# Per-head output products on their own 32-column strips in the second cross-attention of a Perceiver kernel

## The chip, the cores and the metric

The kernel runs on one core of a Trainium2 chip. The metric is the device time of one execution in microseconds (us). Engines: PE is TensorE (matrix products), PEld its weight loads, DVE is VectorE, ACT is ScalarE, POOL is GpSimd, and SP issues DMAs. A number after L is a line of the kernel.

## The reference, cut to what matters

Two layers of a Perceiver run over 32 sequences of 32 tokens with 512 features. Each layer has a cross-attention to a context of 257 rows of 384 features, a self-attention and an expert block. The change touches only the cross-attention of the second layer (16 heads of 32 features):

```python
q = _split_heads(x @ Wq + bq)
k = _split_heads(y @ Wk + bk)
v = _split_heads(y @ Wv + bv)
scores = jnp.einsum('bhqd,bhkd->bhqk', q, k) * scale
weights = jax.nn.softmax(scores, axis=-1)
out = jnp.einsum('bhqk,bhkd->bhqd', weights, v)
out = out.transpose(0, 2, 1, 3).reshape(x.shape[0], x.shape[1], D_ATT)
return out @ Wo + bo
```

All values are float32. The kernel gets near that precision by splitting each operand into a float16 high part and a float16 rest and adding three products: high by high, high by rest, rest by high.

## The kernel before, in words

The kernel is six stages, one after another, with a barrier between them: `latents`, `cross0`, `middle`, `cross1`, `poly`, `experts`. `cross1` is the stage of the change. It walks over the 32 sequences (`walk`, L1672), and every engine has its own program for one step, written out by hand and tied to the others by semaphores. In step b the keys and values of sequence b are made while the attention of sequence b-1 is done.

- **PE** (L1999 to L2008), in this order: `scores(b-1)`, 48 products with 32 rows and 32 columns of weights and 257 columns of moving data; `keys(b)`, 36 products of 256 columns; `values(b, 0)`, 9 products of 512 columns into `dpO`; `turn_probs(b-1)`, the transposes of the softmax result; `values(b, 1)`, 9 products into `dpV`; and `outputs(b-1)` (L1985). The products called through the helper `product` have the lines L106, L107 and L108, whatever stage they are in.
- **outputs**, before: for each of 4 groups of 4 heads and each of the 2 halves of the keys, three full 128x128 products. All 4 heads of the group are multiplied with the queries of all 4 heads, so the result in `dpO` has 4x4 blocks of 32x32, and only the 4 blocks on the diagonal are wanted. That is 24 products (L106 to L108), and 4 more with 12 rows (L1995) for the last key of the 257, whose probabilities are in `PTt`.
- **DVE** (L1840 to L1858): `softmax_max(b-1)` (L1803, L1805), `high(b+1)` (L1786), `softmax_scale(b-1)` (L1810, L1813, L1815), `key_low(b)` (L1792), `value_low` of the first half (L1798), `probs_low(b-1)` in two halves (L1821) and its last-key part `PTt` (L1823), in every second step `next_low` (L1829, weights of the next stage), `value_low` of the second half, and `out_sum(b-1)` (L1831), which adds the bias to the diagonal blocks, one instruction of 32 partitions for each of 4 blocks (L1836).
- **ACT** (L1914 to L1926): `exps` (L1895), `key_high` (L1884), `value_high` (L1889), `probs_high` (L1901, L1903), `next_high` (L1907) in every second step, and `out_high` (L1912), which rounds the sum of L1836 into `XT`.
- **POOL** (L1769 to L1774): `gather_key(b)` (L1761), `low(b+1)` (L1756), which splits the next context into its float16 rest as soon as DVE has made the high part, and `out_low(b-1)` (L1767).
- **SP** loads the context of a later sequence (L1722, after `low` has freed the buffer), four small pieces of the last key's values (L1730, after `outputs` has freed them), and weights of the next stage (L1738).

The semaphores that matter: `outputs` waits for `d_ptlo`, which counts three for each sequence (the two halves of L1821, and L1823), and for `d_vlo` and the last key's values. `d_o` tells DVE that `outputs` is done, `d_z` tells ACT that the sum is done, `d_pr` counts the five scalings of each sequence (four of L1813, one of L1815), `d_xlo` lets PE start `keys`.

Of the kernel before, what the change touches and what calls it, by code (L numbers as in the profile page):

```python
# [24 lines left out]
ALU = mybir.AluOpType  # L25
# [4 lines left out]
P = 128  # L30
B, S, D = 32, 32, 512
SC, DC = 257, 384
CK, XK = D // P, DC // P
TOK = B * S
NT = TOK // P
BPT = P // S
# [4 lines left out]
H1, HD1 = 16, 32  # L41
# [25 lines left out]
VAT = {}  # L67
_at = 0
for _n, _c in VCOLS:
# [7 lines left out]
STARTS = {"d_klo": 1, "d_vlo": 1, "d_olo": 1, "d_z": 1, "d_exp": 1, "d_pt": 1, "d_xhi": 1, "d_xlo": 1,  # L77
          "e_mf": 2, "e_mlo": 2, "e_down": 1}
# [23 lines left out]
def product(pe, out, left, right, first=True, last=True, shared=False):  # L102

    lh, ll = left
    rh, rl = right
    pe.matmul(out, lh, rh, start=first, stop=False, skip_group_check=shared)  # L106
    pe.matmul(out, lh, rl, start=False, stop=False, skip_group_check=shared)  # L107
    return pe.matmul(out, ll, rh, start=False, stop=last, skip_group_check=shared)  # L108
# [1573 lines left out]
def cross1(st):  # L1682
# [4 lines left out]
    nc, d, sig, sb = st["nc"], st["d"], st["sig"], st["sb"]  # L1687
    XT, K1R, vecs, vecs16, ident = st["XT"], st["K1R"], st["vecs"], st["vecs16"], st["ident"]
    SCALE = HD1 ** -0.5 / (WS * WS)
    G = CK  # L1690
    with ExitStack() as c:
# [4 lines left out]
        v3 = [sb(c, f"dv3_{u}", [3 * G, D], F16) for u in range(2)]  # L1696
# [5 lines left out]
        PT = sb(c, "dPT", [P, 2, G, 2 * P], F16)  # L1702
# [6 lines left out]
        pVs = (pO[:, :, :].rearrange("p g n -> p (g n)"), pV[:, :])  # L1709
        block = c.enter_context(nc.Block())  # L1710
        hl = lambda t, *ix: (t[(slice(None), 0, *ix)], t[(slice(None), 1, *ix)])
        by_head = lambda k: pO[:, k, :].rearrange("p (j q) -> p j q", j=BPT)
        W5, cols5 = st["W5"], st["W5cols"]
        at5 = [sum(cols5[:n]) for n in range(len(cols5))]
        raw5 = [*st["W5in"][0:12], *st["W5in"][0:2], st["W5in"][12]]
# [32 lines left out]
        @block.gpsimd  # L1748
        def _(pool):
            sig.begin(pool, "d_olo", "d_xlo")  # L1750
            for u in range(2):
                pool.memset(v3[u][:, :], 0.0).then_inc(sig["d_const"], 1)

            def low(b, u):
                pool.wait_ge(sig["d_xhi"], b + 1)
                pool.tensor_tensor(LT[u][:, 1, :, :], xT[u][:, :, :], LT[u][:, 0, :, :], ALU.subtract).then_inc(sig["d_xlo"], 1)  # L1756

            def gather_key(b, u):
                if not isinstance(b, int) or b >= 2:
                    pool.wait_ge(sig["d_s"], b - 1)  # L1760
                pool.tensor_copy(khat[u][:, :, :, FULL:SC], K1R[:, :, :, ds(b, 1)]).then_inc(sig["d_kr"], 1)  # L1761

            def out_low(b):
                pool.wait_ge(sig["d_ohi"], b + 1)
                sig.passed(pool, "pool")
                dst = XT[:, :, :, ds(b * S, S)]
                pool.tensor_tensor(dst[:, 1, :, :], zo[:, :, :], dst[:, 0, :, :], ALU.subtract).then_inc(sig["d_olo"], 1)  # L1767

            def body(b, u, prev, nxt):  # L1769
                gather_key(b, u)  # L1770
                if nxt:
                    low(b + 1, 1 - u)
                if prev:
                    out_low(b - 1)  # L1774

            walk(pool, body, None, lambda: out_low(B - 1))

        @block.vector
        def _(dve):
# [51 lines left out]
            def out_sum(b):  # L1831
                dve.wait_ge(sig["d_o"], b + 1)
                dve.wait_ge(sig["d_olo"], b + STARTS["d_olo"])
                for j in range(BPT):
                    r = slice(j * S, (j + 1) * S)
                    dve.tensor_tensor(zo[r, :, :], pO[r, :, r],  # L1836
                                      vecs[r, VAT["bv1"]:VAT["bv1"] + CK].unsqueeze(2).broadcast_to([S, CK, S]), ALU.add)\
                       .then_inc(sig["d_z"], 1)

            def body(b, u, prev, nxt):  # L1840
                if prev:
# [34 lines left out]
        @block.scalar  # L1876
        def _(act):
            sig.begin(act, "d_exp")

            def key_high(b, u):  # L1880
                for m in range(CK):
                    if m % 2 == 0:
                        act.wait_ge(sig["d_k"], 2 * b + m // 2 + 1)
                    act.activation(khat[u][:, 0, m, 0:FULL], pK[m // 2][:, (m % 2) * FULL:(m % 2 + 1) * FULL], ACT.Identity,  # L1884
                                   bias=vecs16[:, VAT["bk1"] + m:VAT["bk1"] + m + 1]).then_inc(sig["d_khi"], 1)

            def value_high(q, u, i):
                act.wait_ge(sig["d_v"], q + 1)
                act.activation(vb[u][:, i, 0, :], pVs[i], ACT.Copy, scale=1.0 / WS).then_inc(sig["d_vhi"], 1)  # L1889

            def exps(b):
                act.wait_ge(sig["d_nm"], b + 1)
                act.wait_ge(sig["d_pt"], 2 * b + STARTS["d_pt"])
                for g in range(G):
                    act.activation(pr[:, g, :], pS[:, g, 0:SC], ACT.Exp, bias=nm[:, g:g + 1], scale=SCALE,  # L1895
                                   accum_out=rsum[:, g:g + 1]).then_inc(sig["d_exp"], 1)

            def probs_high(b, half):
                act.wait_ge(sig["d_pt"], 2 * b + half + 1 + STARTS["d_pt"])
                gs = slice(2 * half, 2 * half + 2)  # L1900
                act.activation(PT[:, 0, gs, :], pS[:, gs, 0:2 * P], ACT.Copy).then_inc(sig["d_pthi"], 1)  # L1901
                if half:
                    act.activation(PTt[:, :], pS[0:3 * G, G - 1, 2 * P:3 * P], ACT.Copy).then_inc(sig["d_pthi"], 1)  # L1903

            def next_high(n):
                act.wait_ge(kept[f"w5_in{n}"], 16)
                act.activation(W5[:, 0, at5[n]:at5[n] + cols5[n]], raw5[n], ACT.Copy, scale=WS).then_inc(sig["d_w5hi"], 1)  # L1907

            def out_high(b):
                act.wait_ge(sig["d_z"], BPT * b + BPT + STARTS["d_z"])  # L1910
                sig.passed(act, "act")
                act.activation(XT[:, 0, :, ds(b * S, S)], zo[:, :, :], ACT.Copy).then_inc(sig["d_ohi"], 1)  # L1912

            def body(b, u, prev, nxt):  # L1914
                if prev:
                    exps(b - 1)
                key_high(b, u)
                value_high(2 * b, u, 0)
                if prev:
                    probs_high(b - 1, 0)  # L1920
                    probs_high(b - 1, 1)
                value_high(2 * b + 1, u, 1)
                if b % 2 == 0 and b >= 2:
                    next_high((b - 2) // 2)
                if prev:
                    out_high(b - 1)  # L1926

            def after():
                exps(B - 1)
                probs_high(B - 1, 0)  # L1930
                probs_high(B - 1, 1)
                out_high(B - 1)

            walk(act, body, None, after)

        @block.tensor
        def _(pe):
# [13 lines left out]
            def values(b, u, i):  # L1951
                if i == 0:
                    if not isinstance(b, int) or b:
                        pe.wait_ge(sig["d_vlo"], 2 * b - 1 + STARTS["d_vlo"])
                        pe.wait_ge(sig["d_z"], BPT * b - BPT + STARTS["d_z"])
                else:
                    pe.wait_ge(sig["d_vlo"], 2 * b + STARTS["d_vlo"])
                for k in range(XK):
                    m = product(pe, pVs[i], hl(LT[u], k, slice(i * P, (i + 1) * P)), hl(Wv, k), k == 0, k == XK - 1)
                m.then_inc(sig["d_v"], 1)  # L1960
# [24 lines left out]
            def outputs(b, u, nxt=1):  # L1985
                pe.wait_ge(sig["d_vlo"], 2 * b + 2 + nxt + STARTS["d_vlo"])
                pe.wait_ge(sig[f"d_v3_{u}"], 32 * b + (64 - 32 * u))
                pe.wait_ge(sig["d_ptlo"], 3 * b + 3)
                for k in range(CK):
                    fs = slice(k * P, (k + 1) * P)  # L1990
                    for i in range(2):
                        cs = slice(i * P + k * S, i * P + (k + 1) * S)
                        product(pe, by_head(k), (vb[u][:, i, 0, fs], vb[u][:, i, 1, fs]), hl(PT, slice(0, G), cs), k == 0 and i == 0, False, True)
                for k in range(CK):
                    m = pe.matmul(by_head(k), v3[u][:, k * P:(k + 1) * P], PTt[:, k * S:(k + 1) * S].unsqueeze(1).broadcast_to([3 * G, BPT, S]),  # L1995
                                  start=False, stop=k == CK - 1, skip_group_check=True)
                m.then_inc(sig["d_o"], 1)

            def body(b, u, prev, nxt):  # L1999
# [10 lines left out]
            def after():  # L2010
                scores(B - 1, (B - 1) % 2)
                turn_probs(B - 1)
                pe.wait_ge(sig["d_z"], BPT * (B - 1) + STARTS["d_z"])
                outputs(B - 1, (B - 1) % 2, 0)

            walk(pe, body, None, after)
# [914 lines left out]
```

## Time and profile before

| | us |
|---|---|
| runs of the kernel before | 1755.2, 1756.78, 1763.71 |
| their median | 1756.78 |
| the profiled execution, its own time | 1754.3 |
| its span in the trace | 1752.5 |

The profile is of one execution. Its span is 1.8 us shorter than that execution's own time, and this execution is 2.5 us under the median. The page gives busy shares of each engine over the whole span and in 40 slices; the other views used below are the windows (busy time of each engine in a stretch), the timeline (instructions of one engine in order of time: start, duration, name, and what ended the idle time before them), the waits by pairs, and the instructions of one tile or line.

### The profile page before, as it was taken

The page shows a single profiled execution, that of the slowest core. Times are in us where ns is not written, and L with a number is a line of the kernel's source. Part 1 is how long each engine was busy: PE and PEld are TensorE (multiplying, and loading weights), DVE is VectorE, ACT ScalarE, POOL GpSimd, SP SyncE. Part 2 cuts the span into 40 slices and gives each one's busy share as a digit, 9 for nine tenths or more (in the row PEclk, how much of TensorE's full clock was granted, in tenths as well). Part 3 has the DMA queues.
Part 4 walks back from the last instruction along what each step waited for, and adds up shares of the span by engine and source line. Part 5 has one row for each costly group of instructions (what it writes and reads, how often), then busy time and mean ns, then how long its engine had stood idle before and what let it go on. Part 6 is the DMA issues. An engine that isn't in the chain of part 4 may idle for free. (4 is left out here: it accounts for less than half of the span.)

```text
span 1752.5 us, 44762 instructions
## 1 busy us (share of the span) xinstructions
PE 1522.9 (87%) x17727; PEld 1063.3 (61%) x17727; DVE 1238.2 (71%) x2855; ACT 905.8 (52%) x1954; POOL 678.2 (39%) x792
## 2 busy tenths in 40 slices
PE   6967999999947997799999999699992699989997
PEld 3534666666635775567766776345551578778876
DVE  7858989998846887588888888377775754454441
ACT  5546777777633443355555555133333465555552
POOL 4547777777610210212211211245552323323332
PEclk9979999999979998899999999799995799999999
DMA  6121111111140000022211110300001775565512
GB/s 231 42 64 32 34 47 47 47 47 47 35 175 1 2 2 1 31 86 86 70 57 38 39 31 18 152 1 14 14 14 66 244 218 146 149 183 158 135 33 71
DMA packets 51301, 127.43 MB, mean 73 GB/s; under 512 B 8144, under 2 KB 20784, under 8 KB 51041
## 3 DMA queue, kind: packets, MB, share of 16 engines
q1 hardware_dynamic: 46066, 112.64, 19.7%
q0 software_dynamic: 5008, 11.64, 3.4%
q8 instruction: 157, 2.57, 0.6%
q14 instruction: 70, 0.57, 0.1%
HBM read 110.83 MB, written 15.68 MB: 72 GB/s over the span
## 5 line engine op out<-in xcount | busy, mean ns | idle before, releaser
L106 PE MATMUL e_pGU<-XT,WB 128*128 128x128 f16 x1344 | 232.3, 222 | 14.2 <-issue 9.0
L108 PE MATMUL e_pGU<-XT,WB 128*128 128x128 f16 x1344 | 232.2, 222 | 4.3 <-issue 4.2
L107 PE MATMUL e_pGU<-XT,WB 128*128 128x128 f16 x1344 | 232.2, 222 | 0.0
L2613 DVE SCALAR_TENSOR_TENSOR WB<-raw,WB 128x1024 f16<-128x1024 f32 x96 | 116.2, 1231 | 79.7 <-ACT WB L2764 79.7
L106 PEld LDWEIGHTS e_pGU<-XT,WB 128*128 128x128 f16 x1344 | 133.6, 99 | 21.2 <-issue 18.8
L108 PEld LDWEIGHTS e_pGU<-XT,WB 128*128 128x128 f16 x1344 | 133.7, 99 | 3.2 <-issue 3.2
L107 PEld LDWEIGHTS e_pGU<-XT,WB 128*128 128x128 f16 x1344 | 133.6, 99 | 1.5
L1767 POOL TENSOR_TENSOR XT<-dzo,XT 128x128 f16<-128x128 f32 x32 | 13.7, 428 | 282.8 <-ACT XT L1912 282.8
L2594 POOL TENSOR_TENSOR XT<-e_mf,XT 128x256 f16<-128x256 f32 x84 | 59.1, 704 | 165.4 <-ACT XT L2778 165.4
L715 POOL TENSOR_TENSOR crn<-css,mhalf 128x8 f32<-128x8 f32 x64 | 112.0, 1750 | 5.3
L2764 ACT ACTIVATE WB<-raw 128x1024 f16<-128x1024 f32 x96 | 97.9, 1044 | 14.7 <-PE e_pY L108 13.7
L2731 DVE SCALAR_TENSOR_TENSOR e_mf<-e_pGU,e_sg 128x256 f32<-128x256 f32 x84 | 35.4, 421 | 84.1 <-ACT e_sg L2776 80.4
L1895 ACT ACTIVATE dpr<-dpS,dnm 128x257 f32<-128x257 f32 x128 | 59.1, 474 | 35.3 <-DVE dnm L1805 35.3
L106 PE MATMUL cpP<-cPT,raw 128*128 128x128 f16 x384 | 69.1, 222 | 8.1 <-DVE raw L810 2.3
L106 PE MATMUL cpK<-W,cLT 128*128 128x512 f16 x192 | 74.3, 387 | 1.0 <-POOL cLT L704 1.0
L107 PE MATMUL cpK<-W,cLT 128*128 128x512 f16 x192 | 73.8, 384 | 0.0
L108 PE MATMUL cpK<-W,cLT 128*128 128x512 f16 x192 | 73.8, 384 | 0.0
L923 ACT ACTIVATE probs<-cpS,cnm 128x289 f32<-128x289 f32 x64 | 31.6, 499 | 78.3 <-DVE cnm L782 78.3
L2778 ACT ACTIVATE XT<-e_mf 128x256 f16<-128x256 f32 x84 | 35.0, 417 | 70.8 <-DVE e_mf L2731 70.8
L108 PE MATMUL cpP<-cPT,raw 128*128 128x128 f16 x384 | 68.4, 220 | 0.0
L107 PE MATMUL cpP<-cPT,raw 128*128 128x128 f16 x384 | 68.4, 220 | 0.0
L2776 ACT ACTIVATE e_sg<-e_pGU 128x256 f32<-128x256 f32 x84 | 31.8, 378 | 63.1 <-PE e_pGU L108 62.4
(571 smaller groups left out, 5500.9 us busy)
## 6 DMA issues: line engine op xcount, KB each, us to landing
raw<-in_WE SPq DMA_DIRECT2D x96, 512.0 KB, 5.8
raw<-in_W SPq DMA_DIRECT2D x37, 512.0 KB, 4.6
ctxin<-in_ctx SPq DMA_DIRECT2D x32, 384.0 KB, 3.5
ctxin<-in_ctxT SPq DMA_DIRECT2D x32, 384.0 KB
cv<-vlat SPq DMA_DIRECT2D x32, 96.0 KB
X<-in_x SPq DMA_DIRECT2D x8, 256.0 KB, 8.5
vlat<-vl SPq DMA_DIRECT2D x8, 256.0 KB, 2.0
dv<-vrem SPq DMA_DIRECT2D x128, 0.8 KB
```

The lines of the kernel that those rows point to most:

```text
L106: pe.matmul(out, lh, rh, start=first, stop=False, skip_group_check=shared)
L107: pe.matmul(out, lh, rl, start=False, stop=False, skip_group_check=shared)
L108: return pe.matmul(out, ll, rh, start=False, stop=last, skip_group_check=shared)
L715: pool.tensor_tensor(rn[i][:, :], ss[i][:, :], mhalf[:, 0:H0], ALU.pow).then_inc(sig[f"c0_rn{i}"], 1)
L923: act.activation(pr[:, g, :], pS[:, g, 0:KEYS], ACT.Exp, bias=nm[:, g:g + 1], scale=1.0, accum_out=rsum[:, g:g + 1]).then_inc(sig["c0_exp" ...
L1895: act.activation(pr[:, g, :], pS[:, g, 0:SC], ACT.Exp, bias=nm[:, g:g + 1], scale=SCALE, accum_out=rsum[:, g:g + 1]).then_inc(sig["d_exp"], 1)
L2594: pool.tensor_tensor(mT[:, 1, 2 * g:2 * g + 2, :], mf[g % 2][:, :].rearrange("p (a n) -> p a n", a=2), mT[:, 0, 2 * g:2 * g + 2, :], ALU.s ...
L2613: dve.scalar_tensor_tensor(WB[w][:, 1, a], ring[n][:, :], WS, WB[w][:, 0, a], ALU.mult, ALU.subtract)\
L2731: dve.scalar_tensor_tensor(mf[g % 2][:, :], pGU[g % 2][:, 2 * T:4 * T], 1.0 / WS, sg[g % 2][:, :], ALU.mult, ALU.mult)\
L2764: act.activation(WB[w][:, 0, a], ring[n][:, :], ACT.Copy, scale=WS).then_inc(sig["e_whi"], 1)
L2776: act.activation(sg[g % 2][:, :], pGU[g % 2][:, 0:2 * T], ACT.Silu, scale=1.0 / WS).then_inc(sig["e_sg"], 1)
L2778: act.activation(mT[:, 0, 2 * g:2 * g + 2, :], mf[g % 2][:, :].rearrange("p (a n) -> p a n", a=2), ACT.Copy)\
```

## The change

The output products are made head by head. The 4 heads of a group have their own strip of 32 columns of the array and 32 partitions of the result, and each multiplies only its own 32 queries. The result is one block of 128 partitions by 4x32 columns, and one instruction adds the bias. PE waits for the two halves of L1821 before the first of them, and for L1823 only before the products of the last key. On POOL, `low` waits for the whole of `softmax_scale`.

```diff
-        by_head = lambda k: pO[:, k, :].rearrange("p (j q) -> p j q", j=BPT)
+        pOut = pO[:, 0, :].rearrange("p (k q) -> p k q", k=CK)
...
             def low(b, u):
                 pool.wait_ge(sig["d_xhi"], b + 1)
+                if b >= 2:
+                    pool.wait_ge(sig["d_pr"], (G + 1) * (b - 1))
                 pool.tensor_tensor(LT[u][:, 1, :, :], xT[u][:, :, :], LT[u][:, 0, :, :], ALU.subtract).then_inc(sig["d_xlo"], 1)
...
             def out_sum(b):
                 dve.wait_ge(sig["d_o"], b + 1)
                 dve.wait_ge(sig["d_olo"], b + STARTS["d_olo"])
-                for j in range(BPT):
-                    r = slice(j * S, (j + 1) * S)
-                    dve.tensor_tensor(zo[r, :, :], pO[r, :, r],
-                                      vecs[r, VAT["bv1"]:VAT["bv1"] + CK].unsqueeze(2).broadcast_to([S, CK, S]), ALU.add)\
-                       .then_inc(sig["d_z"], 1)
+                dve.tensor_tensor(zo[:, :, :], pOut, vecs[:, VAT["bv1"]:VAT["bv1"] + CK].unsqueeze(2).broadcast_to([P, CK, S]), ALU.add)\
+                   .then_inc(sig["d_z"], 1)
...
             def outputs(b, u, nxt=1):
                 pe.wait_ge(sig["d_vlo"], 2 * b + 2 + nxt + STARTS["d_vlo"])
                 pe.wait_ge(sig[f"d_v3_{u}"], 32 * b + (64 - 32 * u))
+                pe.wait_ge(sig["d_ptlo"], 3 * b + 2)
+                for i in range(2):
+                    for n, (a, w) in enumerate(((0, 0), (0, 1), (1, 0))):
+                        for k in range(CK):
+                            for j in range(BPT):
+                                h = slice((k * BPT + j) * HD1, (k * BPT + j + 1) * HD1)
+                                pe.matmul(pOut[j * HD1:(j + 1) * HD1, k, :], vb[u][:, i, a, h], PT[:, w, j, i * P + k * S:i * P + (k + 1) * S],
+                                          start=i == 0 and n == 0 and k == 0, stop=False, skip_group_check=True)
                 pe.wait_ge(sig["d_ptlo"], 3 * b + 3)
                 for k in range(CK):
-                    fs = slice(k * P, (k + 1) * P)
-                    for i in range(2):
-                        cs = slice(i * P + k * S, i * P + (k + 1) * S)
-                        product(pe, by_head(k), (vb[u][:, i, 0, fs], vb[u][:, i, 1, fs]), hl(PT, slice(0, G), cs), k == 0 and i == 0, False, True)
-                for k in range(CK):
-                    m = pe.matmul(by_head(k), v3[u][:, k * P:(k + 1) * P], PTt[:, k * S:(k + 1) * S].unsqueeze(1).broadcast_to([3 * G, BPT, S]),
-                                  start=False, stop=k == CK - 1, skip_group_check=True)
+                    for j in range(BPT):
+                        h = slice((k * BPT + j) * HD1, (k * BPT + j + 1) * HD1)
+                        m = pe.matmul(pOut[j * HD1:(j + 1) * HD1, k, :], v3[u][:, h], PTt[:, k * S:(k + 1) * S],
+                                      start=False, stop=True, skip_group_check=True)
                 m.then_inc(sig["d_o"], 1)
```

The waits on `d_z` in `out_high`, `values` and `after` count one for each sequence instead of four.

## Rows read from the trace of the kernel before

**Rows 1.** The page: span, busy time, and the granted clock in 40 slices.

```profile
span 1752.5 us, 44762 instructions
PE 1522.9 (87%) x17727; PEld 1063.3 (61%) x17727; DVE 1238.2 (71%) x2855; ACT 905.8 (52%) x1954; POOL 678.2 (39%) x792
PEclk9979999999979998899999999799995799999999
```

**Rows 2.** Windows: stretch, length, busy PE, PEld, DVE, ACT, POOL, granted clock, DMA share, GB/s.

```profile
740.14:751.87 11.73, 11.37 (x140) 8.20 (x141) 9.56 (x23) 6.08 (x19) 2.23 (x3) 1.00 0.27 80
...
857.42:869.15 11.73, 11.37 (x140) 8.20 (x141) 10.45 (x24) 6.03 (x19) 2.23 (x3) 1.00 0.25 80
```

**Rows 3.** Timeline of PE over one step: start, duration, instruction.

```profile
856.66 0.38 PE L108 MATMUL dpV<-W,dLT 128*128 128x512 f16 x1
857.41 0.22 PE L106 MATMUL dpO<-dPT,dvb 128*128 128x128 f16 x1 [0.37 <-DVE dPTt L1823]
...
858.69 0.22 PE L108 MATMUL dpO<-dPT,dvb 128*128 128x128 f16 x1
858.84 0.39 PE L1995 MATMUL dpO<-dPTt,dv 12*128 12x128 f16 x4
859.16 0.71 PE L1971 MATMUL dpS<-dk,XT 32*32 32x257 f16 x48
...
868.39 0.38 PE L108 MATMUL dpV<-W,KL 128*128 128x512 f16 x1
869.14 0.22 PE L106 MATMUL dpO<-dPT,dvb 128*128 128x128 f16 x1 [0.36 <-DVE dPTt L1823]
```

**Rows 4.** Timeline of DVE over the same step.

```profile
859.27 1.24 DVE L1836 TENSOR_TENSOR dzo<-dpO,vecs 32x128 f32<-32x128 f32 x4 [0.27 <-PE dpO L1995]
860.54 1.23 DVE L1803 TENSOR_REDUCE dmx<-dpS 128x4 f32<-128x1028 f32 x1
...
863.27 1.32 DVE L1813 TENSOR_SCALAR dpr<-dpr,drinv 128x256 f32<-128x256 f32 x2
...
864.69 0.62 DVE L1813 TENSOR_SCALAR dpr<-dpr,drinv 128x256 f32<-128x256 f32 x2
...
866.87 0.68 DVE L1798 SCALAR_TENSOR_TENSOR dvb<-dpO,dvb 128x512 f16<-128x512 f32 x1
867.47 1.28 DVE L1821 TENSOR_TENSOR dPT<-dpS,dPT 128x512 f16<-128x512 f32 x2
868.67 0.33 DVE L1823 SCALAR_TENSOR_TENSOR dPTt<-dPTt,dthird,dpS 12x128 f16<-12x128 f16 x1
```

**Rows 5.** Timeline of ACT, then of POOL, in the same step.

```profile
865.89 0.60 ACT L1889 ACTIVATE dvb<-dpO 128x512 f16<-128x512 f32 x1 [0.48 <-PE dpO L108]
```

```profile
862.53 1.65 POOL L1756 TENSOR_TENSOR dLT<-ctxin,dLT 128x768 f16<-128x768 f32 x1 [0.82 <-DVE dLT L1786]
```

**Rows 6.** DVE's addition L1836 alone: ns shortest, median, longest.

```profile
L1836 DVE TENSOR_TENSOR dzo<-dpO,vecs x128: 278/286/298, 742.0 to 1106.9; 32x128 f32<-32x128 f32 x128
```

**Rows 7.** Timelines of DVE and PE in the last full step, where POOL has no split.

```profile
1086.45 0.62 DVE L1813 TENSOR_SCALAR dpr<-dpr,drinv 128x256 f32<-128x256 f32 x2
...
1091.50 0.33 DVE L1823 SCALAR_TENSOR_TENSOR dPTt<-dPTt,dthird,dpS 12x128 f16<-12x128 f16 x1
```

```profile
1091.57 0.38 PE L108 MATMUL dpV<-W,dLT 128*128 128x512 f16 x1
1091.97 0.22 PE L106 MATMUL dpO<-dPT,dvb 128*128 128x128 f16 x1
```

**Rows 8.** Timelines of PE in other stages, where strips of 32 and 64 columns run.

```profile
1163.07 0.25 PE L107 MATMUL pl_bO<-pl_pat,pl_v 128*32 128x128 f16 x4
...
1163.46 0.25 PE L108 MATMUL pl_bO<-pl_pat,pl_v 128*32 128x128 f16 x4
```

```profile
305.98 0.28 PE L1107 MATMUL cpO<-cPTt,cv 99*64 99x32 f16 x8
L1107 PE MATMUL cpO<-cPTt,cv x256: 177/183/234, 193.3 to 503.8; 99*64 99x32 f16 x128
```

**Rows 9.** Output products over the stage, and the last ones of it.

```profile
L106 PE MATMUL dpO<-dPT,dvb x256: 216/219/311, 740.1 to 1104.9; 128*128 128x128 f16 x128
L1971 PE MATMUL dpS<-dk,XT x1536: 265/277/280, 730.2 to 1094.2; 32*32 32x257 f16 x192
1102.72 0.26 PE L106 MATMUL dpO<-dPT,dvb 128*128 128x128 f16 x1 [1.89 <-DVE dPTt L1823]
1105.37 0.60 PE L1995 MATMUL dpO<-dPTt,dv 12*128 12x128 f16 x4
```

More of the change, by code:

```diff
@@ L1909, in out_high @@
             def out_high(b):
-                act.wait_ge(sig["d_z"], BPT * b + BPT + STARTS["d_z"])
+                act.wait_ge(sig["d_z"], b + 1 + STARTS["d_z"])
                 sig.passed(act, "act")
@@ L1954, in values @@
                         pe.wait_ge(sig["d_vlo"], 2 * b - 1 + STARTS["d_vlo"])
-                        pe.wait_ge(sig["d_z"], BPT * b - BPT + STARTS["d_z"])
+                        pe.wait_ge(sig["d_z"], b - 1 + STARTS["d_z"])
                 else:
@@ L2012, in after @@
                 turn_probs(B - 1)
-                pe.wait_ge(sig["d_z"], BPT * (B - 1) + STARTS["d_z"])
+                pe.wait_ge(sig["d_z"], B - 1 + STARTS["d_z"])
                 outputs(B - 1, (B - 1) % 2, 0)
```

## The prediction

> **What bounds the kernel now.** I read the page first: PE is the busiest engine, 87% of the span [rows 1], but a share over six stages says nothing about one of them. So next the windows, cut at the starts of two output blocks. A step takes 11.73 us both where DVE has 9.56 us of work and where `next_low` makes it 10.45, and PE is busy for 11.37 at full granted clock [rows 2]. The clock is not an issue in this stage. The timeline of PE shows what the busy share hides. The last `values` product starts at 868.39 and streams for 0.22 (its neighbours start 0.22 apart), so PE could begin `outputs` at 868.61; it begins at 869.14 and names DVE's L1823 as what it waited for [rows 3]. That is 0.53 us lost in each step. The step is therefore a ring through both engines: `outputs` takes from 869.14 - 11.73 = 857.41 to 859.16 on PE, 1.75 us [rows 3]; DVE then adds the bias until 860.5 and only at 860.54 starts the maximum, although the scores, one record of 0.71, were done at 859.87 [rows 3, 4]; from the maximum DVE runs on to the end of L1823 at 869.00 [rows 4], and PE starts again 0.14 later. Out of that ring PE's own work is 11.73 - 0.53 = 11.20.
>
> **The change, part by part.**
>
> DVE's addition. Four instructions on 32 partitions take 1.24 us [rows 4], one of them 0.286 [rows 6]. The new one has 128 partitions and the same 128 elements in each, so I cost it at 0.29 to 0.31, a saving of 0.93. Not all of it reaches the ring: the maximum can't start before the scores are there, 0.71 after PE starts them. It moves from 1.38 after that point (860.54 - 859.16) to some 0.77, a gain of 0.61; the other 0.3 becomes idle time of DVE.
>
> POOL's split. It runs from 862.53 to 864.18 [rows 5]. The pair of scalings beside it takes 1.32, the pair after it 0.62 [rows 4], and in the last full step, where POOL has no split, both pairs could be had for 0.62 [rows 7]. So the later split gives DVE back 0.70. The split itself moves by some 2 us, to about 5 to 7 us after the start of the scores. Queued behind it on POOL are only `out_low` and the next `gather_key`, which are due after the next outputs; `keys`, which waits for it, starts in the next step, over 4 us later; SP's context load needs the split of a whole step before. I cost the wait at nothing; without that cover it would cost up to the 2 us of the move. Beside the split there will now be `key_low` and `value_low`; unmeasured, between 0 and the same 0.70.
>
> What is late next. With 0.61 and 0.70 gained DVE would reach `value_low` at 866.87 - 1.31 = 865.56, but that needs ACT's L1889, which runs from 865.89 to 866.49 because PE's first `values` end then [rows 4, 5]. So DVE waits, and `value_low` comes at about 866.53 instead of 866.87, 0.34 earlier. The last full step shows this already: its scalings are 0.70 faster and there is no `high`, yet PE's stall falls only from 0.53 to 1091.97 - 1091.57 - 0.22 = 0.18 [rows 7]. DVE has about 1 us to spare there, which also covers the extra addition delay in the steps with `next_low`. If it had none, the POOL part would be worth up to 0.70 for each step.
>
> The split wait. PE now needs L1821 and no longer L1823, whose 0.25 to 0.33 [rows 4] run beside the new products. 0.18 less 0.25 is below zero: the stall is gone and PE alone sets the step. L1823 ends 0.1 to 0.3 after PE starts `outputs`, long before the last-key products.
>
> The products. Old: 24 starts 0.056 apart (857.41 to 858.69), 0.15 to the four L1995, 0.32 to the scores [rows 3]. Of both gaps about 0.10 is more than the normal distance and comes where the size of the strips changes. New: 96 + 16 matmuls of 32 moving columns on strips of 32 columns. This shape is not in the trace. Bounds: below, four strips side by side with each one only loading and streaming 32 columns; the 64-column strips have starts 0.28 - 0.18 = 0.10 over three gaps, so 0.03 a round, half of that for half the width, 0.015 for four matmuls or 3.8 ns each [rows 8]. Above, the strips of 32 with 128 moving columns: from 1163.07 to 1163.46 seven rounds of four, 56 ns a round, 14 ns each [rows 8]. Between: the 48 scores, also 32-column strips, start over 0.71 - 0.277 = 0.43 us, 9.2 ns each [rows 3, 9]. I take this one, since it is a long run of short matmuls where the rate of instructions, not the columns, seems to be the limit: 16 tiles of 257 columns side by side would need less. So 96 x 9.2 = 0.88, 16 x 9.2 = 0.15, with 0.10 for the change of strips ahead of each: 1.23 against 1.75.
>
> The sum of a step: PE from the start of the scores (859.16) to the end of `values` (868.61) is 9.45 [rows 3]; plus 1.23 is 10.68. Saved: 1.05 of 11.73. From the first outputs at 740.1 to the last full step's at 1091.97 there are 30 steps [rows 7, 9], 31.5 us. At the edges: the first step's stall 0.4, the last full step's outputs 0.5, and the final block, which runs at the lower clock with nothing beside it: from 1102.72 to 1105.97 [rows 9] I take 0.8 off, 0.3 for L1823, 0.9 for the addition. Together 2.9, in all 34. The profiled execution's 1754.3 becomes 1720. It is 2.5 us under the median of the runs, well within their spread of 8, so I put a measured median at 1721.
>
> Here a rule of the Trainium skill speaks against the change. TensorEngine Tiling (Array Packing), section Instruction Overhead, says a matmul has an overhead of about 60 cycles and tiling should not be taken from a dimension that is already small; TensorE: Matmul & The Clock Gate, in its part on the clock gate, puts the least distance of two starts at about 25 ns. By that the 112 matmuls would take an estimated 2.8 us. The trace disagrees as far as it reaches, with 9.2 ns and 14 ns a start [rows 3, 8].
>
> **The rivals.**
>
> A, the forecast: instruction pace. 1720 and its own range 1712 to 1730.
>
> B, each round of four costs what it costs at 128 columns, 14 ns a matmul: 1.34 + 0.22 + 0.20, and the old 0.1 gap to the scores stays, 1.86. Step 11.3, 0.42 saved, 12.6 + 2 at the edges: 1740. For it: the only rows with the same weights' shape. Against it: 56 ns is just what full 128-column products take, so the moving columns set it.
>
> C, slower: the four strips take turns. The round of 64-column strips took 0.03 us with 32 moving columns [rows 8]; if every matmul needed that alone, `outputs` would take 112 x 0.03 + 0.2 = 3.5 us, the step 13.0, and 30 steps lose 38 us: 1792. It decides from 2.28 us of `outputs` on, about 19 ns for each matmul; there the step is as long as before. Against it: in rows 8 four matmuls of 32 columns fit in 56 ns. The Trainium skill's rule above (same page and part), at its 25 ns, would give an estimated 1774 and belongs to this side.
>
> D, strips at their floor of 3.8 ns: `outputs` 0.6 us, step 10.1, 49 us saved in 30 steps and 3 at the edges: 1702. DVE's 10 us of work in a `next_low` step, with its addition shortened, would just allow it.
>
> E, the change doesn't remove the stall: PE stays tied to DVE by a latency that I don't see, with 0.2 to 0.5 us left in each step: 1726 to 1736. If B comes on top, about 1750, no change that can be told.
>
> **How the numbers follow.** A 0.62, B 0.12, C 0.05, D 0.08, E 0.13 (of it 0.04 together with B). 0.5%, or 9 us, is what a measurement of this kernel can tell from no change, so under 1748 is faster. Faster is A, B, D and most of E, 0.91; same is 0.04; slower is C, 0.05. The range takes in A, B, E alone and most of D: 1704 to 1742.
>
> **What the profile after would show.** The step in the windows near 10.7 us. PE from the last `values` product to the first output product 0.3 apart (0.22 and the change of strips) with no wait for DVE; the first output product to the first score 1.1 to 1.2. One L1836-like row of 128x128 at 0.3 us. All L1813 at about 0.35, and POOL's split after them. DVE waiting for L1889's value once in each step. I am wrong if a pair of output starts is over 14 ns apart on average, if PE still names L1821 or L1823 ahead of `outputs`, if DVE's ring is still closed, or if `keys` waits for POOL.

## The result, and the profile after

The changed kernel takes 1751.84 us, the median of 17 runs (1747.15 to 1759.55), against 1757.08 for the kernel before (17 runs, 1754.19 to 1763.71): a ratio of 0.9965, 95% interval 0.9952 to 0.9977. That is 5 us faster. I had forecast 1721 and a range from 1704 to 1742, so the sign is right and the size is wrong by a factor of about seven (5 us in place of 36). The runs of each kernel lie within 1% of its fastest, but for the profiled run of strips_no_pool, which took 3058.34 us where its other six took 1748.41 to 1754.91, and which no ratio here uses.

The page of the profiled execution, whose own time is 1747.42, beside [rows 1]:

```profile
span 1745.6 us, 50072 instructions
...
PE 1507.7 (86%) x20415; PEld 1050.4 (60%) x20415; DVE 1192.7 (68%) x2759; ACT 906.6 (52%) x1954; POOL 677.5 (39%) x792
...
q8 instruction: 178, 2.92, 0.7%
```

PE has 2688 more products and 15 us less work, DVE 45 us less. The third row is from the page's list of DMA queues (packets, MB, share): 178 packets fetch instructions. The page before has 157 packets there, with 2.57 MB; I hadn't read that line. The 21 packets more go with 2688 products and their 2688 weight loads more, which is 256 instructions to a packet.

The first view to read is again the windows (columns as in [rows 2]), cut at the starts of the scores. One step of PE is now:

```profile
822.89:833.42 10.53, 10.53 (x240) 7.67 (x233) 8.90 (x21) 6.71 (x19) 2.23 (x3) 1.00 0.30 91
...
833.42:845.74 12.32, 10.69 (x240) 7.58 (x231) 8.35 (x22) 6.31 (x19) 2.23 (x3) 1.00 0.27 77
...
969.33:983.72 14.39, 12.14 (x239) 8.19 (x232) 8.45 (x22) 6.42 (x19) 2.23 (x3) 0.88 0.11 29
```

The first of these steps has PE busy all through, and at 10.53 us it is shorter than the 10.68 of my sum. But the next has the same work and takes 12.32. The timeline of PE shows where it stops:

```profile
833.29 0.27 PE L1999 MATMUL dpO<-dPTt,dv 12*32 12x32 f16 x16
833.42 0.48 PE L1970 MATMUL dpS<-dk,XT 32*32 32x257 f16 x31
835.53 0.39 PE L1970 MATMUL dpS<-dk,XT 32*32 32x257 f16 x17 [1.63 <-issue]
```

The 48 scores are one uninterrupted record before the change [rows 3]. Here PE stops after 31 of them, between two products of the same kind with no wait in the program between them, and what ended the idle time is "issue": no semaphore. PE's waits over the stage, added up, hold nothing else:

```profile
PE dpS L1970 <- issue: 19.1, 10, 2.3
PE dpK L107 <- issue: 2.2, 2, 1.6
PE dpK L108 <- issue: 1.2, 1, 1.2
PE dpK L106 <- issue: 1.1, 1, 1.1
```

No wait for DVE is left, so the stall of [rows 3] is gone, and 14 pauses have come. In the steps from 734.43 to 1091.76 they sum up, by the distances of starts, to 27.1 us. Three of them have a second cost, in the third of the steps above. After a pause of 2.25 us or 2.02 us the keys run at half pace. Windows over the keys alone say why: the first is at half pace, the second is the rest of the same keys, the third is from another such step. In nearly the same time the second has 23 weight loads (the fourth column) and the first 13:

```profile
972.56:975.09 2.53, 2.53 (x25) 1.79 (x13) 1.87 (x3) 0.90 (x4) 0.00 (x0) 0.50 0.56 149
975.26:977.77 2.51, 2.51 (x25) 2.24 (x23) 2.35 (x9) 1.59 (x6) 0.57 (x1) 1.00 0.02 6
...
1067.86:1070.61 2.75, 2.75 (x18) 1.90 (x14) 1.98 (x4) 1.17 (x5) 0.00 (x0) 0.50 0.03 7
```

The granted clock is 0.50, the 1.2 GHz level, over these 2.53 and 2.75 us of keys. In the keys that is 1.3 to 1.4 us more in each of the three steps, 4.0 in all. The account of the 31 steps from the first scores to the last closes:

```
before   31 steps, 29 of them 11.69 to 11.73             363.5 us
after    31 x 10.52, undisturbed                         326.2
         14 pauses, in 14 of the 31 steps                 27.1
         half clock behind three of them                   4.0
         sum                                             357.3
```

From the first product of the stage to the first of the next, the stage takes 380.2 us where it took 390.2; without pauses and half clock it would take 349.1. Of the stage's 10 us another 3 are lost outside it: the stage begins at 719.6 in the profile before and at 723.8 after, in code that is the same; in the traces of the kernels below it is 722 to 728, so the profile before was early by chance.

### The profile page after: what moved, and what is told of

It is laid out like the page before. It is cut to its first block and busy times, and to the rows that moved or that the text cites. A ratio compares the mean times of both kernels' runs of the same rounds, so it can differ in the third digit from the quotient of the medians.

```text
span 1745.6 us, 50072 instructions
## 1 busy us (share of the span) xinstructions
PE 1507.7 (86%) x20415; PEld 1050.4 (60%) x20415; DVE 1192.7 (68%) x2759; ACT 906.6 (52%) x1954; POOL 677.5 (39%) x792
## 3 DMA queue, kind: packets, MB, share of 16 engines
q8 instruction: 178, 2.92, 0.7%
```

## The experiments

Where the pauses lie says what they may be. I numbered PE's instructions in the trace (a weight load and its product are two, a wait is one), beginning at one pause. Each of the 14 then lies on a multiple of 256 or one before. The packets of queue q8 are 2.92 MB / 178 = 16 KB each, so 64 bytes an instruction if a packet is 256 of them. A step has some 450 PE instructions in place of some 280, and 320 of them stand together (the 96 + 16 output products and the 48 scores, each with its weight load) and are used in 1.4 us. The DMA view of the window from 833.1 to 834.3 shows one such packet, and the windows view the pause itself:

```profile
q8 instruction: 1, 0.02, 5.1%
```

```profile
833.64:835.52 1.88, 0.26 (x31) 0.06 (x8) 0.67 (x2) 0.31 (x1) 0.59 (x2) 1.00 0.01 5
```

The packet is alone in its window, starts at 833.22 and moves for 0.98 us; PE goes on at 835.53. The queues are all but idle during the pause (0.01), so nothing crowds it out. For 13 of the 14 pauses such a packet starts between 1.2 us before and 0.2 us after PE's last product ahead of the pause, for the other one 1.7 us before it. PE goes on 2.2 to 2.9 us after the packet's start in all 14. Ten of them:

```
packet starts   745.48 789.29 833.22 878.03 891.43 923.95 969.21 1017.17 1064.71 1079.15
PE goes on      747.74 791.54 835.53 880.88 894.02 926.11 971.98 1019.40 1067.20 1081.64
```

**The supply theory:** PE gets its instructions in blocks of 256, one ahead at most, and a block that is used up sooner than the next arrives makes PE stop at the block's end. From the first block that ends in a pause to the last there are 52. Of these, 14 were used in 1.1 to 2.6 us, from the first start to the last one; just these have pauses, and with the pause none took less than 2.96 us. The other 38 were used in 3.0 us or more. **Rivals:** GpSimd's later split holds something up; the number of instructions costs, wherever they stand; or it is the 32-column products themselves, for instance their shared bank.

The first four kernels ran together. **strips_no_pool** takes the added wait of POOL back out; **strips_no_pool_again** is the same kernel, profiled once more.

```diff
-                if b >= 2:
-                    pool.wait_ge(sig["d_pr"], (G + 1) * (b - 1))
```

> The changed kernel without GpSimd's new wait. Theory S: the same number and places of PE instructions, so the same pauses of 1.4 to 2.8 us in some 16 steps and undisturbed steps of 10.5 us, since DVE has the 0.7 us to spare: ratio to the kernel before 0.995 to 0.998, as for the changed kernel. Theory L with the split's wait as its cause: the pauses go, ratio 0.980 to 0.983. DVE's scalings beside the split are long again, 1.3 us for the first pair, under each theory.

> One look at strips_no_pool for a profile that is not disturbed; its times are known. Theory S: undisturbed steps of 10.5 us and pauses at every block boundary whose block was used up in under 3 us, as in the changed kernel; the first pair of scalings beside the split again takes 1.3 us, and DVE reaches value_low late or just in time.

It took 1751.63, ratio 0.9962 (0.9944 to 0.9979). The profile is of the one run more, of 1747.1. The steps there are again 10.52 where undisturbed, 14 have pauses, and all steps together take 357.9 us where they took 357.3. The waits from 745 to 1075 hold 13 of the pauses, these among them:

```profile
PE dpS L1968 <- issue: 17.2, 9, 2.3
PE dpK L107 <- issue: 2.5, 2, 1.6
```

GpSimd is not the cause, and in the changed kernel its wait is worth nothing that shows.

**strips_between_keys** has the changed kernel's products, but `outputs` runs a step later, in the middle of the keys. DVE's addition moves behind the scalings, and the parts of ACT, POOL and SP that hang on it move with it. On PE:

```diff
                 if prev:
                     scores(b - 1, 1 - u)
-                keys(b, u)
+                keys(b, u, 0)
+                if b >= 2:
+                    outputs(b - 2, u)
+                keys(b, u, 1)
                 values(b, u, 0)
...
                 values(b, u, 1)
-                if prev:
-                    outputs(b - 1, 1 - u)
```

> The changed kernel with as many PE instructions, in another order: the scores come right after the values, and the output products of the sequence before stand between the two halves of the next keys (18 wide products on each side). Theory S (supply): PE's instructions come in blocks of 256 and one block more is on its way; a stall comes when a whole block is used up before the next has landed, which only output products next to scores do (320 instructions in 1.4 us). Then the long pauses go: steps of 10.6 to 10.8 us all through, at most 5 us of pauses in all, 28 to 33 us less than the kernel before (ratio 0.981 to 0.985). Theory T (strips): products on 32-column strips hold up the array or the 32x32 scores; then pauses of 2 us stay in about half of the steps, ratio 0.993 to 1.000. Theory L (late signal from DVE or GpSimd): the order on DVE and GpSimd is changed too, so pauses move but stay, and each names a semaphore.

Measured: 1736.74, ratio 0.9882 (0.9855 to 0.9909), better than the change by 0.8% but a little short of the expected 0.981 to 0.985. The steps take 10.97 to 11.73, where I expected 10.6 to 10.8. The pauses in the scores are gone; shorter ones of up to 0.8 us, at block ends again, stand in the output products, where 224 instructions are still together, and a wait of my own making has come:

```profile
PE dpO L2000 <- issue: 5.0, 12, 0.8
PE dpO L106 <- DVE dzo L1840: 2.2, 7, 0.5
```

**wide_split_pool** keeps the old 128-column products and takes the other two parts of the change, the split wait and POOL's:

```diff
                 pool.wait_ge(sig["d_xhi"], b + 1)
+                if b >= 2:
+                    pool.wait_ge(sig["d_pr"], (G + 1) * (b - 1))
...
-                pe.wait_ge(sig["d_ptlo"], 3 * b + 3)
+                pe.wait_ge(sig["d_ptlo"], 3 * b + 2)
                 for k in range(CK):
...
+                pe.wait_ge(sig["d_ptlo"], 3 * b + 3)
                 for k in range(CK):
```

> The kernel before, with its 24 wide output products and four additions, and only the two waits of the change: PE waits for L1823 ahead of the last-key products alone, and GpSimd's split waits for the scalings. The number of PE instructions is that of before. Theory S: no pauses; PE's own 11.2 us set the step (11.2 to 11.3), 14 to 17 us less than before, ratio 0.990 to 0.992, faster than the changed kernel. Theory L (the waits cause the pauses): pauses of 2 us appear here too, ratio 1.00 or over.

Measured: 1741.28, ratio 0.9907 (0.9877 to 0.9937). Every step is 11.20 or 11.21, as expected, with PE busy all of it and not one pause:

```profile
850.00:861.20 11.20, 11.20 (x142) 8.24 (x140) 10.10 (x24) 6.03 (x20) 2.23 (x3) 1.00 0.27 84
```

So the two small parts alone beat the whole change by some 10 us.

**wide_84_zero** is the kernel before with 84 more 32-column products in each step; their weights are zero and they add nothing to `dpO`. They bring the count of the strips kernel to the old code.

```diff
                         product(pe, by_head(k), ...)
+                pe.wait_ge(sig["d_nil"], 1)
+                for n in range(21):
+                    for j in range(BPT):
+                        pe.matmul(pO[j * HD1:(j + 1) * HD1, n % G, 0:S], nil[:, :], PT[:, 0, 0, 0:S], start=False, stop=False, skip_group_check=True)
```

> The kernel before with 84 added products of 32 zero columns by 32 zero moving columns behind the 24 wide ones, which add zero: 168 more PE instructions in a step, as many as the change adds, at the same place, with everything else as before. They cost some 0.66 us of PE for a step, 21 us in all, which lengthen the ring. Theory S: pauses like those of the changed kernel come on top, 15 to 35 us, so 36 to 56 us over the kernel before, ratio 1.020 to 1.032. If the supply of instructions has no part, 21 us and no pauses over 1 us, ratio 1.010 to 1.014.

Measured: 1786.3, ratio 1.0166 (1.0139 to 1.0194), between the two expectations. Undisturbed steps take 12.48, 13 have pauses of 0.2 to 0.8, at block ends again. I had overrated the sum. Probable reasons, which no run tested, are that the old 128-column products stand in the same block and slow its use, and that a pause here partly falls into the stall of [rows 3], which is still there. Neither theory is excluded by this one.

The second group was made to do that: the same 84 products in a step, on wide_split_pool, at two places. **split_84_dense** puts them ahead of the scores, **split_84_apart** between `values(b, 0)` and `turn_probs`, among products of 512 columns. They write zeros into unused columns of `dpS`. The dense kernel has them in one step more, 31 in place of 30.

```diff
+            def zeros():
+                for n in range(21):
+                    for j in range(BPT):
+                        pe.matmul(pS[j * HD1:(j + 1) * HD1, n % G, 3 * P:3 * P + S], nil[:, :], nil[:, 0:S], start=False, stop=False, skip_group_check=True)
```

> wide_split_pool (wide products, the two waits; 11.20 us a step, no pauses) with 84 products of 32 zero columns by 32 zero moving columns put straight ahead of the 48 scores, into columns of the score banks that nothing reads: 264 short instructions in a row. Theory S in its sharper form (a block of 256 PE instructions never takes under 2.9 to 3.7 us from its first instruction to that of the next block): 0.66 us of work and 0.1 for a change of strips in each step, and pauses of 1 to 2.5 us wherever a block ends near the end of the scores, in a third to a half of the steps, 15 to 40 us. In all 40 to 65 us over wide_split_pool, ratio to the kernel before 1.013 to 1.028. Rival N (the number of instructions in a step counts, not their place): the same as split_84_apart.

> The same 84 zero products, the same number of PE instructions in a step, but between the first values and the transposes, with long products on both sides. Theory S: no block is used up in under 4 us, so no pauses; 0.66 us of work and up to 0.3 for changes of strips, a step of 11.9 to 12.15 us in all of them, 22 to 30 us over wide_split_pool, ratio to the kernel before 1.003 to 1.008. Rival N: pauses here as in split_84_dense, ratio 1.013 or more.

Measured: dense 1779.69, ratio 1.0113 (1.0067 to 1.0159), a little under what supply gave for it, with pauses of 0.2 to 0.9 us where I expected 1 to 2.5; apart 1767.79, ratio 1.0056 (1.0036 to 1.0076), as expected. The two intervals just touch, so the pair is read from its traces. PE's waits from 745 to 1075, dense, and then the instruction packets of that window:

```profile
PE dpS L1978 <- issue: 5.3, 7, 0.9
PE dpK L108 <- issue: 1.2, 2, 0.8
PE dpK L107 <- issue: 0.7, 1, 0.7
PE dpK L106 <- issue: 0.2, 1, 0.2
```

```profile
q8 instruction: 47, 0.77, 1.0%
```

Apart, the list of waits in that window is empty, and the packets are as many:

```profile
q8 instruction: 48, 0.79, 1.0%
```

Undisturbed, the dense kernel has the shorter step, 11.97 against 12.11 or 12.12, probably since apart has more changes of strips. Yet in 14 of its steps there are pauses and its mean step is 12.34, which in 30 steps is 7 us more than apart. The medians are 12 us apart, but the dense kernel's own runs differ by 10, and I don't explain the rest. This pair is the proof: the same products, the same number in a step, nearly the same number of packets, and pauses only where they stand close together. It excludes both the number of instructions and the form of the products as causes.

The pair also corrects the theory. PE's timeline around one of the dense pauses:

```profile
1057.61 0.83 PE L1985 MATMUL dpS<-dnil 128*32 128x32 f16 x84
1058.37 0.69 PE L1978 MATMUL dpS<-dk,XT 32*32 32x257 f16 x46
1059.82 0.28 PE L1978 MATMUL dpS<-dk,XT 32*32 32x257 f16 x2 [0.76 <-issue]
```

The block begins with the first products of these rows and takes 2.2 us with its pause, so the 2.96 of the changed kernel is no floor for a block. What stays is the distance from the packet: the packet starts at 1057.48, here just ahead of the block, and PE goes on 2.3 us later.

**strips_apart** is the kernel that the theory asks for: the changed kernel's products in two halves, one between the halves of the keys and one between the halves of the values. Beside the diff of strips_between_keys:

```diff
                 if b >= 2:
-                    outputs(b - 2, u)
+                    outputs(b - 2, u, (0,))
                 keys(b, u, 1)
                 values(b, u, 0)
+                if b >= 2:
+                    outputs(b - 2, u, (1,))
...
-        pVs = (pO[:, :, :].rearrange("p g n -> p (g n)"), pV[:, :])
+        pVs = (pV[:, :], pO[:, :, :].rearrange("p g n -> p (g n)"))
```

DVE's addition stands behind the low parts of the keys. The second half of the values now goes to the bank of `dpO`, so that DVE has the time of `turn_probs` for its addition.

> The strips version with its output products in two parts: the first 48 between the two halves of the next keys, the other 48 and the last-key ones after the first values, which now use the other bank. No run of 256 PE instructions should take under 4 us. Theory S: pauses gone in all steps (strips_between_keys still had 0.2 to 0.8 in most, since 224 of its instructions stood together); steps of 10.8 to 11.0 us all through, the 10.5 of the change plus four more changes of strips of 0.1 each; 22 to 27 us less than the kernel before, ratio 0.984 to 0.988. Theory T (strips hold up the array) or rival N (number): pauses of some 1 us or more stay.

> strips_apart once more for a narrower interval: steps of 10.93 us, 24 us less than the kernel before, ratio 0.984 to 0.988.

Measured: 1733.78, ratio 0.9849 (0.9807 to 0.9891), and in five runs more 1732.59 (1730.83 to 1735.43), ratio 0.9847 (0.9829 to 0.9865). In the profile of the second time 29 of the 30 full steps take 10.92 to 10.94, one 11.18. PE's timeline of such a step, less the keys and values:

```profile
853.80 0.70 PE L1978 MATMUL dpS<-dk,XT 32*32 32x257 f16 x48
...
856.50 0.53 PE L2002 MATMUL dpO<-dPT,dvb 128*32 128x32 f16 x48
...
860.97 0.53 PE L2002 MATMUL dpO<-dPT,dvb 128*32 128x32 f16 x48
861.43 0.27 PE L2010 MATMUL dpO<-dPTt,dv 12*32 12x32 f16 x16
```

The only wait of PE that the view gives from 745 to 1075, and then the packets of that window, no fewer than the 50 that strips_no_pool_again has there:

```profile
PE dpO L2002 <- DVE dvb L1804: 0.8, 1, 0.8
```

```profile
q8 instruction: 54, 0.88, 1.1%
```

I had expected no pause at all, and a few short ones are left. The step of 11.18 has one of 0.25 us inside a record of 48 products, too short for the view and at a block end. In the first profile 28 of the 30 full steps take 10.92 to 10.94, and two take 11.47 and 11.49, each with a pause at a block end. One of them, and then PE's issue waits over the steps:

```profile
870.02 0.47 PE L2002 MATMUL dpO<-dPT,dvb 128*32 128x32 f16 x41
870.86 0.22 PE L2002 MATMUL dpO<-dPT,dvb 128*32 128x32 f16 x7 [0.37 <-issue]
...
PE dpO L2002 <- issue: 0.8, 2, 0.4
```

The block ahead of this pause had lasted 6.7 us. But its packet came late, at 868.42, 4.3 us after the block's first instruction, and PE went on 2.4 us after it. So how long a block lasts doesn't decide alone; when the packet starts does too. What starts it stays open.

The kernel beats both others, that before by 26 us, the changed one by some 20 (the distance of the two ratios, 0.0118). The price of the spread is 0.41 a step against the undisturbed 10.52, for four more changes of strips, so about 0.10 each.

The last group separated the rest. **strips_early_sum** is strips_between_keys with DVE's addition between the two pairs of scalings:

```diff
                     softmax_scale(b - 1, 0)
+                if b >= 2:
+                    out_sum(b - 2)
+                if prev:
                     softmax_scale(b - 1, 1)
```

> strips_between_keys with DVE's addition between the two pairs of scalings instead of behind them, where PE's values waited 0.2 to 0.4 us for it. Theory S: undisturbed steps of 10.75 to 10.8 us, but the 224 output instructions still stand together, so pauses of 0.2 to 0.9 us stay at block ends, in over half of the steps: mean step 10.9 to 11.1, ratio 0.985 to 0.988.

Measured: 1735.91, ratio 0.9864 (0.984 to 0.9889). The wait for the addition is gone, the undisturbed step is 10.79, and 15 of the 30 full steps are still longer, 10.93 to 11.76. The view gives 13 pauses of up to 0.7 us, all "issue". **pool_only** is the kernel before with POOL's wait, **wide_split** the kernel before with the split wait (both diffs stand above):

> The kernel before with GpSimd's new wait alone. The first pair of scalings falls from 1.32 to 0.62 us; DVE then waits for ACT's value copy, so PE's stall ahead of the output products falls from 0.53 to 0.18 us and no further: steps of 11.38 us, 10 us less, ratio 0.993 to 0.996. If the later split held up the keys, steps would be 11.7 us or longer.

> The kernel before with the split wait of PE alone (L1823 runs beside the wide output products). The stall falls by the 0.25 to 0.33 us of L1823, from 0.53 to 0.2 to 0.28: steps of 11.4 to 11.5 us, 8 to 10 us less, ratio 0.994 to 0.996. With both waits it was 11.20, where PE's own work ends the gain, so the two together give less than their sum.

Measured: pool_only 1749.92, ratio 0.9947 (0.9929 to 0.9965), every step 11.38 to 11.40; wide_split 1752.46, ratio 0.9963 (0.995 to 0.9975), every step but three 11.48 to 11.50. The three parts, by steps: 

```
                       step undisturbed   mean    ratio
before                 11.73              11.73   1
pool_only              11.38              11.38   0.9947
wide_split             11.48              11.49   0.9963
wide_split_pool        11.20              11.20   0.9907
the change             10.52              11.56   0.9965
strips_between_keys    10.97              11.23   0.9882
strips_early_sum       10.79              11.09   0.9864
strips_apart_again     10.93              10.94   0.9847
```

In the seven undisturbed traces with pauses the views put 82 of them in these steps down to "issue", each at a block end by my count. In every one PE goes on 2.2 to 2.9 us after the start of an instruction packet. The four kernels with 128-column products and no added ones use no block in under 8.8 us and have no such pause.

## Why the prediction was right in sign and wrong in size

**The pace of the short products: right as a pace, and here lies the failed step.** I wrote that I take 9.2 ns, "since it is a long run of short matmuls where the rate of instructions, not the columns, seems to be the limit". The 96 products start over 0.75 us, 7.8 ns each, then 0.11 to the last-key products, 0.10 over these and 0.03 to the scores. One undisturbed `outputs` and what is around it:

```profile
855.81 0.38 PE L108 MATMUL dpV<-W,dLT 128*128 128x512 f16 x1
856.12 0.93 PE L1993 MATMUL dpO<-dPT,dvb 128*32 128x32 f16 x96
856.98 0.27 PE L1999 MATMUL dpO<-dPTt,dv 12*32 12x32 f16 x16
857.12 0.70 PE L1970 MATMUL dpS<-dk,XT 32*32 32x257 f16 x48
```

That is 1.00 us from the first output product to the first score where I had 1.23. The failed step is that I took the pace of 96 instructions (the scores and their weight loads) for a rate that 320 can keep. It holds only as long as the blocks last, and I put the supply of instructions at nothing without a reason. The rate has a second price, 27.1 us of pauses and 4.0 us of half clock, and the sum had no term for it. The profiled execution without both would have taken 1716; with them it took 1747.4, where my sum was 1720. The rows that could have warned me were on the page before: 157 instruction packets, and 17727 products with their loads to be fetched through them. Rival E, "a latency that I don't see", names the nearest time with B on top (1750), but it put the delay on PE's tie to DVE, which is gone. None of my rivals had this mechanism.

The Trainium skill has a rule on this, in Runtime: NRT & Kernel Launch, section Instruction fetch mechanics: the instruction memory is refilled in blocks of 16 KiB, 256 instructions, and the cost of crossing a boundary is "mostly hidden". The trace agrees on the block. It doesn't agree on hidden: here 14 of 52 boundaries cost 0.7 to 2.3 us each.

**DVE's addition: right.** One instruction, and the maximum starts 857.92 - 857.12 = 0.80 after the scores where I had 0.77:

```profile
857.12 0.67 DVE L1800 SCALAR_TENSOR_TENSOR dvb<-dpV,dvb 128x512 f16<-128x512 f32 x1
857.72 0.27 DVE L1836 TENSOR_TENSOR dzo<-dpO,vecs 128x128 f32<-128x128 f32 x1
857.92 1.21 DVE L1805 TENSOR_REDUCE dmx<-dpS 128x4 f32<-128x1028 f32 x1
...
860.62 0.62 DVE L1815 TENSOR_SCALAR dpr<-dpr,drinv 128x256 f32<-128x256 f32 x2
...
862.14 1.65 DVE L1794 SCALAR_TENSOR_TENSOR dk<-dpK,vecs,dk 128x256 f16<-128x256 f32 x4
864.47 0.69 DVE L1800 SCALAR_TENSOR_TENSOR dvb<-dpO,dvb 128x512 f16<-128x512 f32 x1 [0.68 <-ACT dvb L1888]
865.08 1.28 DVE L1823 TENSOR_TENSOR dPT<-dpS,dPT 128x512 f16<-128x512 f32 x2
866.28 0.33 DVE L1825 SCALAR_TENSOR_TENSOR dPTt<-dPTt,dthird,dpS 12x128 f16<-12x128 f16 x1
```

**POOL's split: right, and its cost really zero.** The pair of scalings takes 0.62 [rows 4: 1.32], and `key_low` beside the split takes 1.65 where it took 1.66 without, so the bound of 0.70 that I had set for it is at its lower end. How POOL disturbed the scalings is shown by the instructions of one line: first one scaling of the profile before, from the window 863.2 to 863.5, then all 128 before, then all 128 after:

```profile
L1813 DVE TENSOR_SCALAR dpr<-dpr,drinv x1: 1054/1054/1054, 863.3 to 863.3; 128x256 f32<-128x256 f32 x1
```

```profile
L1813 DVE TENSOR_SCALAR dpr<-dpr,drinv x128: 342/352/1404, 734.3 to 1099.0; 128x256 f32<-128x256 f32 x128
```

```profile
L1815 DVE TENSOR_SCALAR dpr<-dpr,drinv x128: 345/352/357, 738.5 to 1096.4; 128x256 f32<-128x256 f32 x128
```

One scaling took 1.05 us and ended 0.15 after the split (864.18); the next one took its normal 0.34. So it looks held until POOL's instruction ended rather than slowed. The Trainium skill, SBUF — State Buffer, section SBUF: two separate sides, says that the port pair of the two engines is an exclusive lock held for a whole instruction; these rows agree with that, and no run tested it. The split now starts 862.38 - 857.12 = 5.3 us after the scores (I had 5 to 7), and no keys wait for it.

**What is late next: right.** DVE waits for L1888 in each step, 0.68 in the row above. pool_only is the clean test: its step is 0.35 shorter, as the last full step of before had shown [rows 7], and not 0.70.

**The split wait: right.** wide_split gains 0.25, the time of L1823 as far as it stuck out. The values to the outputs are 856.12 - 855.81 = 0.31 apart, no wait between.

**The edges: a little low.** The final block, from the last scores to the next stage, went from 16.1 us to 12.2. I had 2.0 for it.

**Rival C** is refuted for products side by side on four strips, with 7.8 ns. So is, for them, the Trainium skill's rule of about 60 cycles for each matmul (TensorEngine Tiling (Array Packing), section Instruction Overhead) or 25 ns between two starts (TensorE: Matmul & The Clock Gate, Part 1 on the clock gate).

What is shown and what is inferred: that the pauses come from many short instructions standing close together, and not from their number, their form, POOL or DVE, is shown by the pair of 84 products and by strips_apart. That the thing that is late is the block of instructions is inferred, from the multiples of 256, the packets of 16 KB, the even distance of 2.2 to 2.9 us from packet to go-on, and the absence of a semaphore. That PE behaves as if only one block were ahead of it is also inferred; no run varied that. What sets the start of a packet, and so how soon a block may be used up, is not shown.

## What to carry to other kernels

When a change replaces few long instructions by many short ones, count the instructions that stand together, weight loads included, and the time in which PE uses up any 256 of them. In the changed kernel each block used in 2.6 us or less was followed by a pause, and three of the longer pauses brought the half clock behind them. Over 3 us is no guarantee: strips_apart had two pauses of 0.4 us behind blocks of 6.7 us. Short products are cheap if they are spread among long ones, at about 0.10 us for each change of strips. And test the parts of a change alone: here two waits moved by a few lines gave 16 us, and the large part took back 10 of them until it was spread.

## What was not expected of the hardware

- PE can stop with nothing to wait for, at multiples of 256 instructions, for up to 2.3 us. In the 14 pauses of the changed kernel it went on 2.2 to 2.9 us after the start of an instruction packet that itself moved for 0.9 to 1.3 us, and it did so in all other traces with pauses.
- The granted clock was 0.50 over the first 2.5 to 2.8 us of keys behind three pauses of 2.02 to 2.25 us, but not behind others as long (2.16 us up to 747.74, 2.26 us up to 880.88). What tells them apart stays open.
- On four strips of 32 columns, products of 32 moving columns start every 7.8 ns, weight loads beside them, and a change to scores of the same strip size costs no gap (0.03 us), where one of another size costs 0.10.
